# Second bias of an expert network added from rows, and expert 0 left out of the gathered slots, in a fused patch, state-space and expert kernel

## The chip, the cores and the metric

The kernel runs on one core of a Trainium2 chip. The metric is the device time of one execution in microseconds. The kernel before was run three times: median 1464.79 us, from 1464.52 to 1469.24. A profiled execution of it took 1463.54 us.

## The reference, cut to what matters

The input is 16 images, cut into 196 patches each, and 16 texts of 512 vectors. Patches are projected to width 192, a state-space layer runs over the batch axis (16 steps in time for each of the 708 positions), and then every one of the 708 x 16 = 11328 tokens goes through a mixture of nine experts:

```python
xt = x.reshape(-1, d)                                   # after a layer norm
route_prob = softmax(xt @ Ws + bs)
p = max(route_prob); routes = argmax(route_prob)
h = gelu(einsum('td,edf->tef', xt, W1) + b1)            # 192 -> 768
out = einsum('tef,efd->ted', h, W2) + b2                # 768 -> 192
common = out[:, 0, :]
sel = out[t, routes[t], :]
final = where(routes == 0, common * (p / stop_gradient(p)), p * sel + (1 - p) * common)
h = h + final
```

Expert 0 is applied to every token. A token that is routed to expert 0 needs nothing else. All others need their own expert as well, weighted with p.

## The kernel before, in words

The work runs in four stages. Each engine has its own instruction stream, with semaphores between them.

1. **Patches** (to about 120 us). Pixels are loaded, turned and multiplied.
2. **State-space stage** (to about 760 us). 30 groups of 3 tiles; a tile is 128 tokens (8 positions x 16 times). It writes for each token the residual row h and the normalised row, split into a high and a low float16 half, to `ffn_rows`, and the turned normalised columns to `n_cols`. It also writes `routes` and `weights`. Beside it the expert weights are rounded into float16 pairs. L1048 clears `b2h`, L1214 to L1221 make `g_scale_row` and the two float16 halves of both biases, and L631 to L639 pass the halves through memory into `W1E` and `b2h`.
3. **Common stage** (about 760 to 1075 us; `common_pipeline`, L502). Expert 0 for all tokens, 30 groups, in steps. In step n TensorE does the first layer of group n in three pieces (`first_layer`, L1785) and between them the second layer of group n-1, one tile at a time (`second_layer`, L1801). A tile's second layer is 18 products of 192 columns and one more, L1814, which adds b2 by a product of a constant row with `b2h`. ScalarE does the gelu and the high half (L1005, L1008), the vector engine the low half (L1497) and `add_common` (L1506), which adds weight x result to the row h. SyncE's queue moves the data (`common_step`, L684): in step n it loads the columns of group n+1 (L664, L665), stores the finished rows of group n-1 to `ffn_rows` (L682) as soon as the vector engine has done the last tile, waits until that store has landed (L676), because the buffer is the same one, and loads the rows h of group n+1 into it (L677). Steps 18 to 27 are a hardware loop, the others are written out. Beside this the routing is worked out by the vector engine (`route_step`, L1466), POOL (L825 to L830) and TensorE (L1769, L1778): tokens are sorted by expert into slots of 256. In steps 5 to 13 the vector engine marks ten tiles (L1434, L1436), POOL scales the marks (L828, L830), and TensorE sums them one step later (L1778).
4. **Slot stage** (about 1078 us to the end; `slot_pipeline`, L518, written out). 53 slots of 256 tokens of one expert. For slot t POOL issues two indirect gathers of 128 rows from `ffn_rows` (L839); in its order the two scatters of slot s (L847) are followed by the two gathers of slot s+4, in whose buffers the rows of slot s were. TensorE does, in step t, 30 products of 256 columns (L1847, first layer of slot t), 6 transposes for slot t+1 (L1855), and 36 products of 192 columns for slot t-1 (L1867 to L1869), closed by two products of `g_scale_row` with `b2h` (L1871). The vector engine makes the low halves (L1537), copies the transposed rows (L1546, L1547) and mixes (L1553); POOL scatters the result to the output. The 53 is a constant of the program: (11328 + 9 x 255) // 256. Slots with no tokens do all the same work.

```python
def gather(t):
    at_least(pool, mix_done, 2 * (t.n - SLOTS_AT_ONCE + 1))
...
def load_c_rows(group):
    at_least(sp, st_base[group.par], 16 * group.j)
```

## Time and profile before

| what | us |
|---|---|
| median of 3 runs | 1464.79 (1464.52 to 1469.24) |
| the profiled execution | 1463.54 |
| its span, from the first to the last instruction | 1461.8 |
| TensorE busy | 1321.7 (90%) |
| VectorE busy | 1004.7 (69%) |
| ScalarE busy | 875.4 (60%) |
| POOL busy | 749.2 (51%) |

Spans of an engine are the times in which it had an instruction in work. Engine names in the rows are PE (TensorE matmul), PEld (its weight load), DVE (vector), ACT (scalar), POOL (GpSimd) and SPq (the queue of SyncE, from which the transfers are issued). PEclk is the granted clock of TensorE as a share of its full 2.4 GHz. "Idle before, releaser" says how long an engine stood still ahead of an instruction and what came last before it went on. A product that streams 192 columns is shown with 246 ns, but products overlap, so that the distance of their starts, not this time, is what one costs.

### The profile page before, as it was taken

How to read it: one execution, taken by the hardware profiler on the slowest of the kernel's cores; microseconds unless marked ns; L12 is line 12 of the kernel's file. 1: busy time of each engine (PE TensorE's matmuls, PEld its weight loads, DVE VectorE, ACT ScalarE, POOL GpSimd, SP SyncE). 2: the span in 40 equal slices, each digit the busy share in tenths (PEclk: the TensorE clock that was granted, in tenths of full speed). 3: DMA queues.
4: the chain of work that ended last, by engine and by line, in shares of the span. 5: the costliest groups of instructions: out<-in, count | busy, mean ns of one | idle time of the engine just before them, and what ended most of it. 6: DMA issues, size and time to landing. Idle time of an engine off the chain costs nothing.

```text
span 1461.8 us, 34395 instructions
## 1 busy us (share of the span) xinstructions
PE 1321.7 (90%) x11551; PEld 1109.1 (76%) x11551; DVE 1004.7 (69%) x2322; ACT 875.4 (60%) x1610; POOL 749.2 (51%) x848
## 2 busy tenths in 40 slices
PE   5976899898999898999969899999979999999996
PEld 5974677677777676777747677777759999999995
DVE  3765989899999999999825777644425555555553
ACT  2313578788887777887645444545535565655653
POOL 5002577777777777777720355100025565565653
PEclk9997999999999999999969999999989999999998
DMA  8975223333333331222131222233322233223231
GB/s 204 248 193 148 71 65 96 101 103 119 101 96 119 119 105 57 78 81 73 66 116 62 89 84 87 82 100 102 93 81 78 80 88 90 80 83 92 85 89 23
DMA packets 110134, 143.52 MB, mean 98 GB/s; under 512 B 11555, under 2 KB 89230, under 8 KB 109879
## 3 DMA queue, kind: packets, MB, share of 16 engines
q1 hardware_dynamic: 96936, 109.60, 24.8%
q0 software_dynamic: 12992, 32.28, 8.1%
q8 instruction: 74, 1.21, 0.3%
q14 instruction: 52, 0.42, 0.1%
q10 hardware_dynamic: 80, 0.00, 0.0%
HBM read 95.11 MB, written 48.45 MB: 98 GB/s over the span
## 4 chain that ended last, share of the span: by engine, by line
PE 55%; DVE 20%; issue 8%; DMA 7%; ACT 5%; POOL 3%; SPq 1%; DVEq 0%; POOLq 0%; ACTq 0%
PE ps L1847 12%; PE ps L1798 7%; PE ps L1647 5%; PE ps L1867 4%; PE ps L1869 4%; PE ps L1868 4%; DVE arena L1237 3%; PE ps L1669 3%; DMA arena<-in_L_ffn_W_dram 3%; PE ps L1679 2%; PE ps L1811 2%; DMA w_all<-in_x_dram 2%; PE ps L1813 2%; PE ps L1812 2%; DVE arena L1161 2%
## 5 line engine op out<-in xcount | busy, mean ns | idle before, releaser
L1537 DVE SCALAR_TENSOR_TENSOR arena<-arena,g_scale 128x512 f16<-128x512 f32 x159 | 119.3, 750 | 135.6 <-ACT arena L1021 135.6
L839 POOL DMA_INDIRECT arena<-ffn_rows,arena x106 | 109.5, 1033 | 187.6 <-issue 187.3
L1018 ACT ACTIVATE arena<-ps,inv_h 128x512 f32<-128x512 f32 x159 | 107.3, 675 | 155.6 <-PE ps L1847 155.6
L1847 PE MATMUL ps<-arena,w_all 128*128 128x256 f16 x1590 | 186.3, 275 | 1.9 <-DVE arena L1547 1.9
L1497 DVE SCALAR_TENSOR_TENSOR arena<-arena,g_scale 128x768 f16<-128x768 f32 (+1 forms) x90 | 92.8, 1039 | 128.8 <-ACT arena L1008 128.8
L1847 PEld LDWEIGHTS ps<-arena,w_all 128*128 x1590 | 154.9, 98 | 22.8 <-issue 2.3
L847 POOL DMA_INDIRECT out_dram<-arena x106 | 107.6, 1015 | 125.2 <-DVE arena L1553 106.9
L1005 ACT ACTIVATE arena<-ps,inv_h 128x768 f32<-128x768 f32 (+1 forms) x90 | 79.9, 888 | 148.6 <-PE ps L1798 148.6
L1798 PE MATMUL ps<-arena,w_all 128*128 128x384 f16 (+1 forms) x900 | 157.5, 328 | 11.1 <-DMA arena<-n_cols 11.1
L1867 PE MATMUL ps<-w_all,arena 128*128 x636 | 156.5, 246 | 1.0 <-DVE arena L1553 1.0
L1869 PE MATMUL ps<-w_all,arena 128*128 x636 | 156.5, 246 | 0.0
L1868 PE MATMUL ps<-w_all,arena 128*128 x636 | 156.5, 246 | 0.0
L532 POOL TENSOR_TENSOR arena<-arena 128x768 f32<-128x768 f32 x60 | 130.9, 2202 | 45.5 <-DVE arena L1262 45.5
L1669 PE MATMUL ps<-arena 128*128 128x64 f32 x1080 | 136.3, 277 | 0.4 <-DVE arena L532 0.4
L1798 PEld LDWEIGHTS ps<-arena,w_all 128*128 128x128 f16 x900 | 87.1, 98 | 64.4 <-issue 10.6
L1811 PE MATMUL ps<-w_all,arena 128*128 128x192 f16 x534 | 131.3, 246 | 1.4 <-issue 0.8
L1669 PEld LDWEIGHTS ps<-arena 128*128 128x128 f32 x1080 | 131.7, 195 | 0.9 <-DVE arena L532 0.7
L1813 PE MATMUL ps<-w_all,arena 128*128 128x192 f16 x534 | 131.3, 246 | 0.0
L1812 PE MATMUL ps<-w_all,arena 128*128 128x192 f16 x534 | 131.2, 246 | 0.0
L804 POOL TENSOR_TENSOR arena<-arena,D_bc 128x384 f32<-128x384 f32 x90 | 84.5, 965 | 69.8 <-DVE arena L1247 68.5
L1021 ACT ACTIVATE arena<-arena,g_scale 128x512 f16<-128x512 f32 x159 | 114.8, 722 | 5.2
L1237 DVE SCALAR_TENSOR_TENSOR arena<-arena,ps 128x768 f32<-128x768 f32 x120 | 111.3, 944 | 4.0 <-ACT arena L903 3.8
(287 smaller groups left out, 3428.1 us busy)
## 6 DMA issues: line engine op xcount, KB each, us to landing
ffn_rows<-arena SPq DMA_DIRECT2D x30, 576.0 KB, 3.6
arena<-in_txt_dram SPq DMA_DIRECT2D x128, 96.0 KB
arena<-in_L_ffn_W_dram SPq DMA_DIRECT2D x18, 576.0 KB, 6.0
w_all<-in_x_dram SPq DMA_DIRECT2D x16, 588.0 KB
n_cols<-arena SPq DMA_DIRECT2D x30, 288.0 KB, 3.2
arena<-n_cols SPq DMA_DIRECT2D x30, 288.0 KB, 3.1
ffn_rows<-arena SPq DMA_DIRECT2D x29, 289.5 KB, 2.7
arena<-ffn_rows SPq DMA_DIRECT2D x29, 288.0 KB, 2.9
```

Of the source, the lines that this page charges most:

```text
L532: return eng.tensor_tensor(M_all[:, k].rearrange("p h (n j) -> p h n j", j=TIMES), g, d, ALU.mult)
L1237: dve.scalar_tensor_tensor(dst, dst, 1.0, ps[0:n, b:b + 2, 0:384], ALU.add, ALU.mult).then_inc(silu_done, 1)
L1537: dve.scalar_tensor_tensor(g_lo[t.par][:, cs, :], g32[i].rearrange("p (c t) -> p c t", c=2), g_scale[:, 0:1], g_hi[t.par][:, cs, :], ALU.m ...
L1669: last = nc.tensor.matmul(ps[:, Y_BANK[k], h * HEADDIM:(h + 1) * HEADDIM], M_all[:, k, h, :], xs[prv.par][:, k, h * HEADDIM:(h + 1) * HEAD ...
L1798: last = nc.tensor.matmul(o, W[0:n, 0, c * P:(c + 1) * P], r, start=m == 0, stop=m == 4)
L1811: nc.tensor.matmul(o, hi, W2hi[:, 0, c, :], start=c == 0, stop=False)
L1812: nc.tensor.matmul(o, hi, W2lo[:, 0, c, :], start=False, stop=False)
L1813: nc.tensor.matmul(o, lo, W2hi[:, 0, c, :], start=False, stop=False)
L1847: last = nc.tensor.matmul(o, W[0:n, bass.ds(e, 1), c * P:(c + 1) * P], r, start=m == 0, stop=m == 4)
L1867: nc.tensor.matmul(o, hi, wc(W2hi, c), start=c == 0, stop=False)
L1868: nc.tensor.matmul(o, lo, wc(W2hi, c), start=False, stop=False)
L1869: nc.tensor.matmul(o, hi, wc(W2lo, c), start=False, stop=False)
```

## The change

- **b2 by the vector engine.** The products L1814 and L1871 go, with `b2h` and `g_scale_row`. b2 is scaled once and written to memory as float32 rows (9 x 192). Expert 0's row is loaded for all partitions into `b2_common`. In the common stage the vector engine adds weight x b2 to the rows h, three instructions in a step, between the first two low halves. In the slot stage POOL gathers the expert's row for 128 partitions with a third indirect transfer behind the two of `gather`, and the vector engine adds it to the rows, two instructions, ahead of the third low half.
- **Expert 0's tokens.** The common stage's finished rows are stored to the output as well, for every token, one transfer for each tile on SyncE's queue, behind the store of L682. The load of rows (L677) waits for those stores too, and POOL waits for all of them ahead of the first gather. The slot stage then overwrites the rows of all tokens of experts 1 to 8. The sorting is over eight experts, so that there are (11328 + 8 x 255) // 256 = 52 slots.
- SyncE's common steps are all written out instead of a loop for steps 18 to 27.

```diff
-SLOTS = (TOKENS + EXPERTS * (SLOT - 1)) // SLOT
+OWN = EXPERTS - 1
+SLOTS = (TOKENS + OWN * (SLOT - 1)) // SLOT
...
                     sp.wait_ge(bias_v, 4)
-                    for r, (one, two) in enumerate(((b1_hi, b2_hi), (b1_lo, b2_lo))):
-                        sp.dma_start(b1_rows[r].rearrange("(p c) -> p c", c=B1C), one[:, :]).then_inc(st_b, 16)
-                        sp.dma_start(b2_rows[r].rearrange("(p c) -> p c", c=B2R), two[:, :]).then_inc(st_b, 16)
-                    sp.wait_ge(st_b, 64)
+                    for r, half in enumerate((b1_hi, b1_lo)):
+                        sp.dma_start(b1_rows[r].rearrange("(p c) -> p c", c=B1C), half[:, :]).then_inc(st_b, 16)
+                    sp.dma_start(b2_rows.rearrange("e d -> (e d)").rearrange("(p c) -> p c", c=B2R), b2_s[:, :]).then_inc(st_b, 16)
+                    sp.wait_ge(st_b, 48)
...
-                    sp.dma_start(b2h[0:2, :, :].rearrange("a e f -> a (e f)"), b2_rows).then_inc(ld_experts, 16)
+                    sp.dma_start(b2_common[:, :], b2_rows[0:1, :].to_broadcast([P, D])).then_inc(ld_experts, 16)
...
             def load_c_rows(group):
                 dram, rows_ = row_block(group)
                 at_least(sp, st_base[group.par], 16 * group.j)
+                at_least(sp, st_out[group.par], 16 * GT * group.j)
                 sp.dma_start(rows_[:, :, 0:D], dram[:, :, D:2 * D]).then_inc(ld_rows[group.par], 16)
...
+            def store_out(group):
+                for k in range(tiles_of(group)):
+                    tile = group.n * GT + k
+                    n0 = tile * POS_TILE + (N_PATCH if tile < TEXT_TILES else -N_TEXT)
+                    n = POS_TILE if tile < TEXT_TILES else min(POS_TILE, N_PATCH - n0)
+                    sp.dma_start(out[:, n0:n0 + n, :].rearrange("b n d -> n b d"),
+                                 c_rows[group.par][0:n * TIMES, k, 0:D]).then_inc(st_out[group.par], 16)
...
                 if valid(prv):
                     store_base(prv)
+                    store_out(prv)
                 if valid(nxt):
                     load_c_rows(nxt)
-            common_pipeline(sp, common_step)
+            for n in range(-1, GROUPS + 1):
+                common_step(Group(n // 2, n % 2))
...
             pool.wait_ge(st_base[1], 16 * (GROUPS // 2))
+            pool.wait_ge(st_out[0], 16 * GT * (GROUPS // 2))
+            pool.wait_ge(st_out[1], 16 * (GT * (GROUPS // 2) - 1))
...
+                pool.indirect_dma_start(b2_row[t.r], None, b2_rows,
+                                        bass.IndirectOffsetOnAxis(ap=expert_ids[:, t.n:t.n + 1], axis=0),
+                                        bounds_check=EXPERTS - 1, oob_is_err=False).then_inc(f_bias[t.r], 16)
...
-            dve.memset(b2h[:, :, :], 0.0)
...
-                sc.step(dve.tensor_scalar(g_scale_row[:, :], ones[:, :], g_scale[:, :], None, ALU.mult))
+                sc.step(dve.tensor_tensor(out_scale[:, :], g_scale[:, :], scale[:, 3:4], ALU.mult))
...
+                rc.step(dve.tensor_scalar(is_common, routes[:, :], 0.5 - EXPERTS, float(2 * SL * P), ALU.is_lt, ALU.mult))
...
+                rc.link(dve.tensor_tensor(slot, slot, is_common, ALU.add))
...
+                def add_bias():
+                    if not valid(prv):
+                        return
+                    at_least(dve, c_w_done, 2 * (prv.n + 1))
+                    for k in range(tiles_of(prv)):
+                        dve.scalar_tensor_tensor(c_rows[prv.par][:, k, 0:D], b2_common[:, :], c_w[prv.par][:, k:k + 1],
+                                                 c_rows[prv.par][:, k, 0:D], ALU.mult, ALU.add).then_inc(c_bias, 1)
...
                 low_half(0)
+                add_bias()
                 low_half(1)
                 add_common(0)
...
+                if slot_valid(prv):
+                    dve.wait_ge(f_rows[prv.r], 32 * (prv.j + 1))
+                    dve.wait_ge(f_bias[prv.r], 16 * (prv.j + 1))
+                    for k in range(2):
+                        base = tok_row[prv.r][k][:, D:2 * D]
+                        dve.scalar_tensor_tensor(base, b2_row[prv.r], tok_row[prv.r][k][:, 2 * D:ROW_W], base, ALU.mult, ALU.add).then_inc(bias_added, 1)
                 low_half(2)
...
-                    nc.tensor.matmul(o, g_scale_row[:, :], b2h[:, 0, :], start=False, stop=True).then_inc(c2_mm, 1)
+                    last.then_inc(c2_mm, 1)
...
-                    for k in range(2):
-                        nc.tensor.matmul(ps[:, 5 + k, 0:D], g_scale_row[:, :], b2h[:, bass.ds(ep, 1), :], start=False, stop=True).then_inc(two_mm, 1)
+                            if c == FCH - 1:
+                                last.then_inc(two_mm, 1)
```

The routing steps of the vector engine and of TensorE work on 8 x 90 marks in place of 9 x 90, and on 104 half slots in place of 106.

## Rows read from the trace of the kernel before

**Rows 1.** Busy time by stretch; columns PE, PEld, DVE, ACT, POOL, clock, DMA share, GB/s

```profile
965.00:1062.00 97.00, 96.54 (x876) 76.44 (x875) 43.66 (x80) 54.23 (x62) 0.00 (x0) 1.00 0.32 97
1099.00:1451.00 352.00, 348.50 (x3808) 328.23 (x3805) 183.25 (x359) 204.06 (x306) 207.85 (x203) 1.00 0.29 82
```

**Rows 2.** Timeline of TensorE over one slot; start, length, line, tiles, count

```profile
1431.10 0.33 PE L1871 MATMUL ps<-b2h,g_scale_row 128*128 x2
1431.26 3.46 PE L1847 MATMUL ps<-arena,w_all 128*128 128x256 f16 x30
...
1437.87 0.33 PE L1871 MATMUL ps<-b2h,g_scale_row 128*128 x2
```

**Rows 3.** Timeline of POOL in one slot; in brackets idle before, releaser

```profile
1208.62 1.02 POOL L847 DMA_INDIRECT out_dram<-arena  x1 [1.76 <-DVE arena L1553]
...
1212.60 1.02 POOL L839 DMA_INDIRECT arena<-ffn_rows,arena  x1 [0.30 <-issue]
```

**Rows 4.** Timeline of TensorE in the common stage, third bias product of two steps

```profile
994.93 0.25 PE L1814 MATMUL ps<-b2h,g_scale_row 128*128 128x192 f16 x1
...
1004.53 0.25 PE L1814 MATMUL ps<-b2h,g_scale_row 128*128 128x192 f16 x1
```

**Rows 5.** Timeline of SyncE's queue, a written-out step and then a looped step

```profile
917.21 0.39 SPq L682 DMA_DIRECT2D ffn_rows<-arena  x1
...
920.70 0.47 SPq L665 DMA_DIRECT2D arena<-n_cols  x1
...
997.09 0.40 SPq L682 DMA_DIRECT2D ffn_rows<-arena  x1
...
1001.49 0.51 SPq L665 DMA_DIRECT2D arena<-n_cols  x1
```

**Rows 6.** Line L665, its transfers from issue to landing, us

```profile
DMA to landing us min/median/max: 2.5/2.9/4.3
```

**Rows 7.** Line L1798, what its idle time waited for; us in total, times

```profile
  DMA arena<-n_cols: 15.6, 9
```

**Rows 8.** The chain that ended last, from the common stage to the slot stage

```profile
1075.03 2.04 DMA ffn_rows<-arena
```

**Rows 9.** VectorE at the end of a slot; in brackets idle before, releaser

```profile
1436.70 0.75 DVE L1537 SCALAR_TENSOR_TENSOR arena<-arena,g_scale 128x512 f16<-128x512 f32 x1
1438.15 0.74 DVE L1553 SCALAR_TENSOR_TENSOR arena<-ps,arena 128x192 f32<-128x192 f32 x2 [0.71 <-PE ps L1871]
```

**Rows 10.** Timeline of POOL around its one pause in the slot stage

```profile
1276.33 1.02 POOL L847 DMA_INDIRECT out_dram<-arena  x1 [1.79 <-DVE arena L1553]
...
1282.35 1.02 POOL L839 DMA_INDIRECT arena<-ffn_rows,arena  x1 [0.30 <-DVE arena L1553]
...
1287.79 1.02 POOL L839 DMA_INDIRECT arena<-ffn_rows,arena  x1 [0.30 <-issue]
```

**Rows 11.** Waits in the slot stage; us in total, times, longest

```profile
PE ps L1855 <- DMA arena<-ffn_rows,arena: 0.4, 1, 0.4
```

**Rows 12.** Line L585, its issue time on SyncE's queue, nanoseconds

```profile
L585 SPq DMA_DIRECT2D arena<-in_txt_dram x128: 588/589/1934, 102.1 to 587.1; - x128
```

**Rows 13.** DMA issues from 690 us on: count, size of one, median us to landing

```profile
ffn_rows<-arena SPq DMA_DIRECT2D x29, 289.5 KB, 2.7
...
out_dram<-arena POOLq DMA_INDIRECT x106, 2.4
...
ffn_rows<-arena SPq DMA_DIRECT2D x1, 193.0 KB, 2.0
```

**Rows 14.** VectorE in a step that marks places

```profile
894.16 1.59 DVE L1516 TENSOR_SCALAR arena<-weights,neg_inv_out,inv_out 128x3 f32<-128x3 f32 x1
...
900.85 1.02 DVE L1497 SCALAR_TENSOR_TENSOR arena<-arena,g_scale 128x768 f16<-128x768 f32 x1 [2.47 <-ACT arena L1008]
```

**Rows 15.** POOL in the same step

```profile
892.59 3.13 POOL L828 TENSOR_TENSOR arena<-arena 128x1060 bf16<-128x1060 bf16 x1 [4.52 <-DVE arena L1434]
895.82 4.66 POOL L830 TENSOR_SCALAR arena<-arena 128x1060 bf16<-128x1060 bf16 x1
```

More of the change, by code:

```diff
@@ L186, in build_kernel @@
                       for i in range(2)]
-        b2h = sb("b2h", [P, EXPERTS, D], f16)
+        b2_common = sb("b2_common", [P, D])
         B1C, B2R = E1W // P, 16
@@ L288, in build_kernel @@
         mixed = [[ex.take(D) for _ in range(2)] for _ in range(2)]
+        b2_row = [ex.take(D) for _ in range(SLOTS_AT_ONCE)]
         rt = Area(max(co.at, ex.at))
         fE = [rt.take(SLOT // 2).bitcast(f16) for _ in range(2)]
-        onehot = rt.take(EXPERTS * TILES).rearrange("p (e k) -> p e k", e=EXPERTS)
-        running = rt.take(EXPERTS * TILES)
-        no_add = rt.take(EXPERTS * TILES)
-        to_slot = rt.take(EXPERTS * TILES).rearrange("p (e k) -> p e k", e=EXPERTS)
+        onehot = rt.take(OWN * TILES).rearrange("p (e k) -> p e k", e=OWN)
+        running = rt.take(OWN * TILES)
+        no_add = rt.take(OWN * TILES)
+        to_slot = rt.take(OWN * TILES).rearrange("p (e k) -> p e k", e=OWN)
         iota_q = rt.take(P // 2).bitcast(bf16)
@@ L299, in build_kernel @@
         row_p1 = rt.take(1)
-        seg0, count, before, total_e, tiles_e, tile_end, slot0 = [rt.take(EXPERTS) for _ in range(7)]
-        slot, is_pad = [rt.take(TILES) for _ in range(2)]
+        seg0, count, before, total_e, tiles_e, tile_end, slot0 = [rt.take(OWN) for _ in range(7)]
+        slot, is_pad, is_common = [rt.take(TILES) for _ in range(3)]
         slot_q, slot_i = [rt.take(TILES // 2).bitcast(bf16) for _ in range(2)]
@@ L1390, in which_expert @@
                 rc.link(dve.memset(no_add, 0.0))
-                for e in range(EXPERTS):
-                    rc.step(dve.tensor_scalar(onehot[:, e, :], routes[:, :], float(e - EXPERTS), None, ALU.is_equal))
+                for e in range(OWN):
+                    rc.step(dve.tensor_scalar(onehot[:, e, :], routes[:, :], float(e + 1 - EXPERTS), None, ALU.is_equal))
             def count_rows():
@@ L1404, in first_slots @@
                 dve.wait_ge(rt_count, 1)
-                rc.step(dve.tensor_copy(before, ps[:, 6, 0:EXPERTS]))
-                rc.link(dve.tensor_scalar(total_e, ps[:, 6, 16:16 + EXPERTS], float(SLOT - 1), None, ALU.add))
+                rc.step(dve.tensor_copy(before, ps[:, 6, 0:OWN]))
+                rc.link(dve.tensor_scalar(total_e, ps[:, 6, 16:16 + OWN], float(SLOT - 1), None, ALU.add))
                 rc.link(dve.tensor_copy(cnt_i, total_e))
```

48 lines of the change are left out of this document (26 added, 22 removed).

## The prediction

> **What bounds the kernel now.** I read the stages first, then in each of the two that the change touches the engine that never rests, then what stands just behind it.
>
> By stretch [rows 1], TensorE is busy in 96.5 of 97 us of the common stage and in 348.5 of 352 us of the slot stage, at a granted clock of 1.00. POOL has 208 us there, the vector engine 183. So work taken from TensorE shows in the time, as long as nothing else is near. Two things are near.
>
> In the slot stage the two closing bias products start at 1431.10 and again at 1437.87 [rows 2]: a slot lasts 6.77 us. From their start to that of the next 30 products 0.16 us pass, so two bias products cost 0.16 us. POOL [rows 3] starts a slot's first scatter at 1208.62 and its last gather at 1212.60: three steps of 1.33 us, and with the fourth (1.02 and a gap of 0.30) 5.30 us of work. It stood idle for 1.76 us before, of which 0.30 is the gap that every issue has. Its spare time is 1.46 us in a slot: room for one more indirect transfer of 1.33 us and hardly more.
>
> In the common stage a step lasts 9.60 us [rows 4]. Behind it stands SyncE's chain. Columns for the next step are queued behind the load of rows, and that one behind the landing of the store. The store L682 of one looped step is issued at 997.09, the column load L665 at 1001.49 [rows 5], and it lands 2.9 us later [rows 6], at 1004.4. TensorE needs the columns at 1004.61, just behind the product that starts at 1004.53 [rows 4]. The cover is 0.2 us in a path that spans two steps (19.2 us). Where it is gone already, TensorE waits for these columns: 15.6 us in nine places [rows 7], the first at the stage's start.
>
> **Slot stage, part by part.** One slot fewer takes away 6.77 us. The two bias products take away 0.16 us in each of 52, so by TensorE alone a slot would last 6.61 and the stage 52 x 6.61 = 343.7 us in place of 53 x 6.77 = 358.8. Two additions on the vector engine come in. Bounds for one: above, the 0.75 us of L1537, 512 wide with both inputs in SBUF; below, its share by width, 0.28 [rows 9]. I take 0.39, near the 0.37 that each of the pair L1553 takes [rows 9]. They stand before the third low half, which ends at 1437.45; the mix starts only at 1438.15 after an idle time of 0.71 [rows 9]. The 0.78 us fills that gap to within 0.1 us, and the low half is not needed by TensorE before the next slot. Nothing on the path; without that cover it would be 0.1 to 0.5 us at the mix, which only starts the scatter.
>
> The third gather of a slot is on POOL. At the steady rate its cycle is 5.30 + 1.33 = 6.63 us. After POOL's one pause it worked without rest: from 1282.35 to 1287.79 four steps took 5.44 us [rows 10], 1.36 each, so five take 6.80. With five transfers POOL is never at rest, which is like those rows, yet most steady ones last 1.33. I take 6.70. This is above TensorE's 6.61: **POOL becomes the bound by 0.09 us a slot**. For 48 slots it is 4.3 us (4 slots are gathered ahead). To this comes the pause: the gather at 1282.35 is 2.0 us behind 1276.33 + 3.98, and TensorE waited 0.4 us for it [rows 11]. So gathers come some 1.6 us before they are needed. This slack now goes once, and what is behind it is not made good: 4.3 + 2.0 - 1.6 = 4.7 us. The stage lasts 343.7 + 4.7 = 348.4 in place of 358.8 + 0.4: **-10.8 us**. With 6.63 it is -14.2, with 6.80 -6.0, without a pause and all in the slack -15.5. The bias rows are needed a whole slot after the gathered tokens, so where they land costs nothing.
>
> **Common stage.** TensorE loses three products of 0.08: 9.36 in place of 9.60. The vector engine has three additions more, 1.2 us of a step in which it works 4.3 of 9.6 us (43.66 of 97.00) [rows 1]; they delay the second low half by some 0.4 us and not the third, behind which the store waits. SyncE's queue issues three stores to the output behind L682, in the access pattern of L585: 0.59 us each [rows 12], 0.63 with the gap. The last is issued 0.43 + 2 x 0.63 = 1.69 us behind L682. Its landing is not in the trace. A scatter of as much data lands in 2.4 us, its own issue included; 289.5 KB take 2.7 and 193 KB 2.0 [rows 13], which drawn on to 96 KB gives 1.3. If the four stores share the engines at 0.7 us for 96 KB, all are down at 2.7 + 2.1 = 4.8. So the load of rows waits until 3.0, or 4.8, in place of 2.7. I take 3.8: **1.1 us later** (0.3 to 2.1), because the issue of the third store overlaps with the first one's transfer.
>
> By the Trainium skill (page "DMA: Bandwidth & Descriptors", section on the anatomy of one DMA) a transfer has a fixed cost of some 2 us whatever its size. That would put the landing at about 1.69 + 2.2 = 3.9 us, an estimate by that page, and the delay at 1.2; rows 13 show less for 193 KB (2.0 in all).
>
> Against this stands the writing-out of the loop: 3.49 us from store to column load in place of 4.40 [rows 5], 0.9 less. Two bias products less ahead of the third piece give 0.16. The path is then 19.0 - 0.9 - 0.2 + 1.1 = 19.0 us for two steps, 9.5 each. So about ten regular steps gain 0.1 each (-1.1 us) where the products would give 0.24. In steps before 18, which are written out already, four waits of TensorE for columns grow by 0.9 to 1.1, two of them on one path (+2.7), and steps in between without a wait gain 0.24 (-1.5 with the last steps). The first looped steps lose a wait of 0.5 us and a late landing (-0.9).
>
> The eight marking steps are on a chain over vector engine, POOL and TensorE. There L1516, three numbers wide, takes 1.59 us and ends as L828 does [rows 14, 15]: the two engines hold each other up. Their marks shrink by 2% and two products go (-0.2 us a step), three additions come into just this place. Bounds: -0.2, and +0.9 (all three delay the third low half). I take +0.1, as the vector engine waits 2.47 us for ScalarE ahead of the third low half [rows 14], which covers the 1.2 us: +0.8. The stage: **0 us** (-5, if all is covered, to +8).
>
> **The rest.** Between the stages POOL waits for the last store, 2.04 us [rows 8]; now two more follow it, of 0.63 each, and land about as the single one: **+1.1** (0.5 to 2). The first gathers are delayed only from the second slot on, which has time. Clearing `b2h`, one product of the scale row and two short operations on b2's halves go, all beside the load of pixels or one long step: **-0.3** (0 to -1).
>
> **Sum.** -10.8 + 0 + 1.1 - 0.3 = -10.0 us. The profiled execution, 1463.54, would be 1453.5; the median of the runs shown is 1.25 above it, so 1454.8.
>
> **The rivals.**
>
> *All is covered* (chance 0.13). The stores land early and POOL keeps its 1.33 us with the pause in the slack. Then -5 - 15.5 + 0.8 - 0.5: about -20, 1445. For it: TensorE alone is full in both stages. Against it: the cover is 0.2 us in one stage, nothing in the other.
>
> *The output stores block the columns* (0.16). They land at 4.8 us or later. One more microsecond costs half in the ten regular steps, and all of it at the four places that wait already, 9 us together. With 2.1 in place of 1.1 the result is 1464, no change. For it: SyncE's queue is in order and its cover small. Against it: stores of three times the size land in 2.7 us [rows 13].
>
> *POOL is held up by the added additions* (0.06), and the kernel is slower. What L1516 shows [rows 14, 15] would then hold for gathers: each of two additions keeps POOL waiting for its 0.39 us, the cycle is 6.70 + 0.78 = 7.48, and 48 x 0.78 = 37 us come on top: 1492. It decides from a cycle of 6.91 on (no gain), 7.00 for slower. Against it: the gather at 1212.60 takes 1.02 us whatever two-input work L1537 does beside it, and the steady scatters as well. The Trainium skill (page "SBUF — State Buffer", section "Who interferes with whom") says that a vector instruction with two SBUF inputs contends with a GpSimd instruction that reads SBUF and not with one that only writes. By that rule this case hangs on what an indirect issue reads.
>
> **How the numbers follow.** The forecast, with POOL just the bound and SyncE's gain and loss in balance, has 0.65. A measurement of this kernel can tell 0.3%, 4.4 us, from no change: faster means below 1460.4. The bounds of its terms reach from 1447 to 1462; with parts of the two rivals beside it the range is 1446.5 to 1462. Faster: 0.65 + 0.13 + 0.03 of the second rival, 0.81. Same: 0.13. Slower: 0.06.
>
> **What would show it.** In the slot stage POOL's waits for the mix (1.76 us a slot) shrink to the 0.30 of an issue, and TensorE waits for gathered rows in small pieces; a slot lasts 6.65 to 6.75 us. If it lasts 6.61 with POOL resting, the first rival holds; if indirect issues last longer than 1.1 us, the third. In the common stage the load of rows is issued 3.8 us behind L682 and regular steps last 9.5. Above 9.8 the second rival holds. The step that I trust least is that landing.

## The result and the profile after

The changed kernel takes 1509.53 us (median, 1506.79 to 1511.85), the kernel before 1466.9 us beside it (1464.52 to 1469.24): the ratio is 1.0295, interval 1.0277 to 1.0312. It is slower by 43 us. The forecast was 1454.8 us, with a range of 1446.5 to 1462, so the time moved the other way. The profiled execution took 1509.93 us, with a span of 1508.2 in place of 1461.8.

The 46.4 us between the two spans, stage by stage (read from the first product of the common stage, the first gather and the first transposes of the slot stage; predicted values behind):

| stretch | before | after | difference | predicted |
|---|---|---|---|---|
| start to first common product | 760.7 | 762.4 | +1.7 | -0.3 |
| first common product to first gather | 317.4 | 342.1 | +24.7 | +1.1 |
| of this, last store of rows to first transposes | 7.8 | 9.4 | +1.6 | +1.1 |
| first transposes of the slot stage to the end | 379.0 | 398.9 | +19.9 | -10.8 |

(The third row overlaps the two beside it. The sum is that of the first, second and fourth, 46.3; 0.1 lies between gather and transposes.)

Two stages lost about 20 us each, so I read them apart. **The stages by stretch**, as start:end, length, then busy time and instructions of PE, PEld, DVE, ACT, POOL, then granted clock, DMA share, GB/s. The kernel before, its common stage:

```profile
760.70:1075.00 314.30, 298.88 (x2685) 235.91 (x2685) 183.05 (x311) 160.55 (x180) 62.32 (x18) 0.99 0.28 88
```

The kernel after, its common stage, a steady piece of it, and the slot stage:

```profile
762.40:1100.00 337.60, 301.72 (x2596) 231.55 (x2596) 210.84 (x401) 160.65 (x180) 58.72 (x18) 0.97 0.35 107
...
965.00:1065.00 100.00, 89.54 (x764) 67.62 (x762) 50.34 (x109) 48.80 (x54) 0.00 (x0) 0.97 0.38 115
1110.00:1497.00 387.00, 354.18 (x3718) 322.31 (x3718) 218.78 (x466) 208.25 (x312) 295.58 (x253) 0.98 0.37 87
```

TensorE rested 0.5 us in 97 before [rows 1] and now rests 10.5 in 100. In the slot stage it rests 33 of 387 us, where it rested 3.5 of 352. In the whole common stage its idle time went from 15.4 to 35.9 us, and its busy time from 298.9 to 301.7, although the 90 bias products of 0.08 us are gone. So the 23.3 us by which this stretch grew are 20.5 more of waiting, 7.2 saved, and a remainder of 10.0 by which the other products were slower.

**The waits** from 700 us to the end, each as idle time, number, longest; PE is the product itself, PEld the loading of its weights, and the two overlap:

```profile
PEld ps L1894 <- DMA arena<-ffn_rows,arena: 40.4, 37, 2.6
PE ps L1894 <- DMA arena<-ffn_rows,arena: 39.9, 35, 9.9
PE ps L1837 <- DMA arena<-n_cols: 31.9, 16, 4.9
```

The third of these waits in the kernel before:

```profile
PE ps L1798 <- DMA arena<-n_cols: 11.1, 6, 4.9
```

TensorE's products wait for columns in 16 places, not 6, and for 31.9 us, not 11.1. ([Rows 7] count the waits of the weight loads with them; so counted it is 50.9 us in 26 places in place of 15.6 in 9.) For gathered rows the products wait 39.9 us. Of this 9.9 is the first wait, between the stages, and 30.0 us in 34 places is in the slot stage, where it was 0.4 in one [rows 11].

**SyncE's queue in the common stage** (L689 was L682, L697 the new stores, L684 was L677, L670 was L665):

```profile
1049.40 0.36 SPq L689 DMA_DIRECT2D ffn_rows<-arena  x1
1049.81 1.93 SPq L697 DMA_DIRECT2D out_dram<-arena  x3
1053.95 0.36 SPq L684 DMA_DIRECT2D arena<-ffn_rows  x1
1054.35 0.49 SPq L670 DMA_DIRECT2D arena<-n_cols  x1
1054.88 0.51 SPq L671 DMA_DIRECT2D arena<-n_cols  x1
```

The load of rows is issued 4.55 us behind the store (4.53 to 4.68 in the four steps ahead of it), not 3.8. The three issues take 0.64 each, as was foreseen. **TensorE's first products** of three steps show what follows:

```profile
972.92 5.11 PE L1837 MATMUL ps<-arena,w_all 128*128 128x384 f16 x20 [4.46 <-DMA arena<-n_cols]
...
1038.05 3.44 PE L1837 MATMUL ps<-arena,w_all 128*128 128x384 f16 x20 [1.10 <-DMA arena<-n_cols]
...
1057.99 3.44 PE L1837 MATMUL ps<-arena,w_all 128*128 128x384 f16 x20 [1.04 <-DMA arena<-n_cols]
```

Two regular steps last 1057.99 - 1038.05 = 19.94 us, against 19.2 before and 19.0 predicted. Steps further ahead waited longer, and there the same 20 products take 5.11 us in place of 3.44: the wait costs its own length and 1.7 us behind it. The stretches that hold such steps show a granted clock of 0.92 (760 to 835 us) and 0.96 (835 to 925), where it was 0.96 and 1.00 before. Five steps have such slow products, and together they lose 8.1 us by it, most of the remainder of 10.0.

**POOL in the slot stage.** Steps of a slot are two scatters (L870), two gathers of tokens (L859) and the new gather of bias rows (L862). Start, length, what it is, and the idle time before it:

```profile
1233.41 1.00 POOL L870 DMA_INDIRECT out_dram<-arena  x1 [0.30 <-issue]
1234.72 2.39 POOL L859 DMA_INDIRECT arena<-ffn_rows,arena  x1 [0.30 <-issue]
1237.42 1.02 POOL L859 DMA_INDIRECT arena<-ffn_rows,arena  x1 [0.31 <-issue]
1238.74 1.00 POOL L862 DMA_INDIRECT arena<-b_rows,arena  x1 [0.30 <-issue]
1240.04 1.02 POOL L870 DMA_INDIRECT out_dram<-arena  x1 [0.30 <-issue]
1241.37 1.01 POOL L870 DMA_INDIRECT out_dram<-arena  x1 [0.30 <-issue]
1242.68 2.36 POOL L859 DMA_INDIRECT arena<-ffn_rows,arena  x1 [0.31 <-issue]
```

POOL has no rest, and one gather lasts 2.4 us in place of 1.02. From gather to gather it is 7.96 us here. The group of all these gathers (shortest, median, longest in ns) shows how they spread:

```profile
L859 POOL DMA_INDIRECT arena<-ffn_rows,arena x104: 994/1051/2402, 1104.5 to 1481.0; - x104
```

Half are unharmed, and 41 of 104 last over 1.3 us. Over all indirect issues of POOL, those of 1.12 us and more last 38.5 us longer than at 1.03 each; this sum is called the excess below. **The vector engine beside the long gather** (L1585 are the additions, L1569 the low half, L1592 the mix):

```profile
1234.60 0.27 DVE L1579 COPY arena<-ps 64x256 f16<-64x256 f16 x1
1234.80 0.73 DVE L1585 SCALAR_TENSOR_TENSOR arena<-arena 128x192 f32<-128x192 f32 x2
1235.45 0.73 DVE L1569 SCALAR_TENSOR_TENSOR arena<-arena,g_scale 128x512 f16<-128x512 f32 x1
1236.12 0.73 DVE L1592 SCALAR_TENSOR_TENSOR arena<-ps,arena 128x192 f32<-128x192 f32 x2
```

Two additions and the third low half have both inputs in SBUF and run back to back from 1234.80 to 1236.18. I call such a row of instructions without a gap a train. The gather that starts at 1234.72 ends at 1237.11, 0.93 us behind that train. The other long ones read alike: an issue that lasts 1.72 us, 2.07 us or 1.28 us (a scatter) starts when the train has 0.80, 1.15 or 0.38 us left. So in this kernel a held issue lasts what is left of the train and 0.9 us. Of the gathers 46 start on the train or up to 0.10 us ahead of it, and 45 are held. The mix, with one input in PSUM, holds none. That two additions cost POOL 0.78 us each slot by their own length was the third rival's price; the train costs nothing in one slot and up to 1.4 in another, and a slot lasts 7.42 us on average (1121.87 to 1485.27 over 49 slots), nearly the 7.48 of that rival.

### The profile page after: what moved, and what is told of

Same layout as the page of the kernel before. It is cut to its first block, busy times and chain, and to the rows that moved or that the text cites. A ratio compares the mean times of both kernels' runs of the same rounds, so it can differ in the third digit from the quotient of the medians.

```text
span 1508.2 us, 34141 instructions
## 1 busy us (share of the span) xinstructions
PE 1319.9 (88%) x11284; PEld 1090.2 (72%) x11284; DVE 1061.1 (70%) x2507; ACT 871.7 (58%) x1604; POOL 831.8 (55%) x896
## 4 chain that ended last, share of the span: by engine, by line
PE 34%; DVE 20%; DMA 17%; issue 13%; POOL 6%; ACT 5%; SPq 3%; DVEq 0%; POOLq 0%; ACTq 0%
DMA arena<-ffn_rows,arena 7%; PE ps L1837 6%; PE ps L1686 5%; DVE arena L1259 3%; DMA arena<-n_cols 3%; POOL arena L859 3%; PE ps L1708 3%; PE ps L1718 3%; DMA out_dram<-arena 3%; DMA arena<-in_L_ffn_W_dram 2%; PE ps L1908 2%; PE ps L1906 2%; PE ps L1907 2%; POOL out_dram L870 2%; DVE arena L1183 2%
## 5 line engine op out<-in xcount | busy, mean ns | idle before, releaser
L859 POOL DMA_INDIRECT arena<-ffn_rows,arena x104 | 141.1, 1357 | 200.9 <-DMA out_dram<-arena 169.4
L1569 DVE SCALAR_TENSOR_TENSOR arena<-arena,g_scale 128x512 f16<-128x512 f32 x156 | 116.4, 746 | 138.4 <-ACT arena L1044 138.4
L1837 PE MATMUL ps<-arena,w_all 128*128 128x384 f16 (+1 forms) x900 | 164.5, 338 | 32.0 <-DMA arena<-n_cols 31.9
L1886 PE MATMUL ps<-arena,w_all 128*128 128x256 f16 x1560 | 182.8, 275 | 1.9 <-DVE arena L1579 1.9
L538 POOL TENSOR_TENSOR arena<-arena 128x768 f32<-128x768 f32 x60 | 130.9, 2201 | 46.3 <-DVE arena L1284 46.3
L870 POOL DMA_INDIRECT out_dram<-arena x104 | 109.0, 1048 | 47.6 <-issue 29.9
## 6 DMA issues: line engine op xcount, KB each, us to landing
ffn_rows<-arena SPq DMA_DIRECT2D x29, 289.5 KB, 2.7
```

The costliest lines, as they stand in the source:

```text
L859: pool.indirect_dma_start(tok_row[t.r][k], None, ffn_rows, bass.IndirectOffsetOnAxis(ap=row_ids[:, i:i + 1], axis=0), bounds_check=ROWS - ...
L870: pool.indirect_dma_start(out_rows, bass.IndirectOffsetOnAxis(ap=out_ids[:, i:i + 1], axis=0), mixed[t.par][k], None, bounds_check=TOKENS ...
L1837: last = nc.tensor.matmul(o, W[0:n, 0, c * P:(c + 1) * P], r, start=m == 0, stop=m == 4)
L1886: last = nc.tensor.matmul(o, W[0:n, bass.ds(e, 1), c * P:(c + 1) * P], r, start=m == 0, stop=m == 4)
```

## The experiments

The two theories that I took to the chip: **H**, the additions hold POOL's issues, and POOL without rest hands that on to TensorE; **S**, the stores to the output delay the columns queued behind them. Rivals were that the third gather is simply too much for POOL, that the additions cost in the common stage, and that the writing-out of SyncE's steps or the length of the train decides. The table has the measured medians, the ratio to the kernel before on the same chip with its interval, and from the profile: first common product to first gather, first transposes to the end, token gathers over 1.3 us (of 104, or 106 in the kernel before and in e6), and the excess. Kernels e1, e2, e10 and e13 leave out a part of the arithmetic, as said at each.

| kernel | median | ratio | common | slot | long | excess |
|---|---|---|---|---|---|---|
| before | 1466.9 | 1 | 317.4 | 379.0 | 0 | 0.4 |
| after | 1509.53 | 1.0295 (1.0277 to 1.0312) | 342.1 | 398.9 | 41 | 38.5 |
| e1 no additions | 1468.55 | 0.9998 (0.9977 to 1.0018) | 336.3 | 363.5 | 0 | 1.4 |
| e2 no third gather | 1473.8 | 1.0054 (1.0037 to 1.0072) | 339.7 | 370.6 | 34 | 42.1 |
| e3 additions in PSUM | 1470.85 | 1.0032 (1.0014 to 1.005) | 341.5 | 366.7 | 1 | 3.9 |
| e4 columns first | 1478.48 | 1.0068 (1.0051 to 1.0085) | 311.3 | 406.3 | 45 | 45.9 |
| e5 e3 and e4 | 1445.88 | 0.9856 (0.9834 to 0.9877) | 311.0 | 367.6 | 1 | 4.1 |
| e6 before, columns first | 1459.52 | 0.9971 (0.9953 to 0.9988) | 315.1 | 379.6 | 0 | |
| e7 products, columns first | 1457.0 | 0.9949 (0.993 to 0.9968) | 318.3 | 372.1 | 0 | |
| e8 additions moved up | 1469.67 | 1.0021 (1.0002 to 1.0041) | 339.9 | 363.5 | 0 | 1.7 |
| e9 e4 and e8 | 1441.33 | 0.9832 (0.9809 to 0.9855) | 311.0 | 363.5 | 0 | 3.0 |
| e10 no output stores | 1478.72 | 1.0093 (1.0065 to 1.0121) | 311.1 | 398.8 | 44 | 39.3 |
| e11 products, old order | 1477.94 | 1.0089 (1.006 to 1.0117) | 337.7 | 371.9 | 0 | |
| e12 additions moved down | 1471.48 | 1.0031 (1.0011 to 1.0051) | 339.7 | 365.1 | 1 | 3.7 |
| e13 one SBUF input | 1475.08 | 1.0071 (1.0051 to 1.0092) | 339.6 | 373.1 | 13 | 9.9 |

A profiled execution is up to 8 us above its kernel's median, so spans and medians are not mixed below. The common stage is the same in seven of these kernels (after, e1, e2, e3, e8, e12, e13), and it lasts from 336.3 to 342.1 us in them: differences of a few us between two profiles tell nothing there.

The times expected were too high for six of the thirteen: e1, e2, e3 and e4 came out 3 to 9 us below their ranges, e5 1 us and e11 just below. e8 was missed by more, and e13 had more long gathers and a longer slot stage than expected. What the theories said of the gathers and stages is what tells them apart below.

### The slot stage

**e1, the additions dropped, the third gather kept.** The experts' own b2 is left out of the slots.

```diff
-                    for k in range(2):
-                        base = tok_row[prv.r][k][:, D:2 * D]
-                        dve.scalar_tensor_tensor(base, b2_row[prv.r], ..., base, ALU.mult, ALU.add)
...
```

> The changed kernel without the two vector additions of a slot; the third gather stays, and the experts' own b2 is left out of the slot stage. Theory 1 (a POOL issue that starts while the vector engine runs instructions with two SBUF inputs back to back waits for the end of that train): no issue lasts longer than 1.3 us, POOL's five take 6.65 to 6.7 us, slots last about 6.65, the slot stage falls by 28 to 32 us and the time to 1477 to 1482. Theory 2 (five issues and the larger traffic of the queue make the gathers late, whatever the vector engine does): gathers stay at 1.5 to 2.4 us, and the time stays above 1500.

No gather is long any more, and the stage lasts 363.5 us:

```profile
L859 POOL DMA_INDIRECT arena<-ffn_rows,arena x104: 995/1020/1220, 1100.4 to 1440.9; - x104
```

379.0 - 15.5 = 363.5 is what the prediction gave for a stage that TensorE alone sets. It fell by 35.4 us, not by the 28 to 32 expected. Five indirect issues in a slot cost it nothing. The rival "too much for POOL" is out.

**e2, the third gather dropped, the additions kept** (they add expert 0's row in place of the slot's own).

> The changed kernel without the third gather; the two additions stay and take the row of expert 0 in place of the expert's own. Theory 1: first gathers of 1.4 to 2.4 us stay in the trace wherever their start falls on the train of additions and low half, but POOL has 1.3 us of rest in a slot to take them, so TensorE waits little: slots of 6.6 to 6.75 us, time 1477 to 1484. Theory 2: long gathers vanish with the third one, same time. What tells them apart is the length of the gathers: a share of them above 1.4 us by theory 1, none by theory 2.

```profile
L859 POOL DMA_INDIRECT arena<-ffn_rows,arena x104: 994/1045/2365, 1100.1 to 1443.7; - x104
...
1253.51 2.32 POOL L859 DMA_INDIRECT arena<-ffn_rows,arena  x1 [0.31 <-issue]
...
1256.61 1.02 POOL L867 DMA_INDIRECT out_dram<-arena  x1 [0.78 <-DVE arena L1588]
```

34 gathers are held, up to 2.37 us, with a larger excess than in the changed kernel, and yet the stage lasts 370.6 us. Behind a long gather POOL still rests 0.78 us for the mix: the 1.46 us of rest [rows 3] takes most of the hold up. The holds cost 7.1 us here (370.6 against e1's 363.5) and 35.4 with the third gather. So the full loss needs both parts of the change, the additions that make issues long and the third gather that takes the rest away. Only e1 and e2 together tell this.

**e3, the same additions on the products' result in PSUM**, behind the products and ahead of the mix: one input is in PSUM.

```diff
+                        dve.tensor_tensor(ps[:, 5 + k, 0:D], ps[:, 5 + k, 0:D], b2_row[prv.r], ALU.add)
                         dve.scalar_tensor_tensor(mixed[prv.par][k], ps[:, 5 + k, 0:D], ...)
```

> The changed kernel with the same bias rows gathered, but added to the products in PSUM ahead of the mix: as many additions, with one SBUF input each. Theory 1: they hold nothing up, gathers last 1.02 to 1.1 us, slots 6.65, time 1477 to 1482. Theory 2, and a theory 3 that it is the vector engine's 0.8 us more work as such: the time stays above 1500.

One gather is long, the excess is 3.9 us, the stage 366.7 us. All arithmetic of the change is there. But this edit moves the additions too, so it did not yet tell inputs from place.

**e8, the additions as they are, but ahead of the first low half** in place of the third.

> The changed kernel with the two additions of a slot moved ahead of the first low half, so that at most two or three instructions with two SBUF inputs follow each other in place of a train of 1.4 us. If the length of the train sets what an issue waits for: no gather above 1.9 us, excess of all issues halved from 38 us, slot stage 370 to 388, time 1481 to 1498. If it is the sum of such instructions that counts, wherever they stand: 1505 to 1512.

I expected part of the hold to stay, and it went: 1469.67 us, no long gather, 363.5 us for the stage. The rows of POOL and, below, of the vector engine (the additions are L1577 here):

```profile
1236.52 1.04 POOL L859 DMA_INDIRECT arena<-ffn_rows,arena  x1 [0.30 <-issue]
1237.88 1.01 POOL L859 DMA_INDIRECT arena<-ffn_rows,arena  x1 [0.31 <-issue]
1239.19 1.00 POOL L862 DMA_INDIRECT arena<-b_rows,arena  x1 [0.30 <-issue]
1240.50 1.02 POOL L870 DMA_INDIRECT out_dram<-arena  x1 [0.30 <-issue]
...
1243.13 1.04 POOL L859 DMA_INDIRECT arena<-ffn_rows,arena  x1 [0.30 <-issue]
```

```profile
1236.64 0.75 DVE L1569 SCALAR_TENSOR_TENSOR arena<-arena,g_scale 128x512 f16<-128x512 f32 x1 [0.58 <-ACT arena L1044]
...
1237.97 0.75 DVE L1569 SCALAR_TENSOR_TENSOR arena<-arena,g_scale 128x512 f16<-128x512 f32 x1
...
1239.75 0.74 DVE L1577 SCALAR_TENSOR_TENSOR arena<-arena 128x192 f32<-128x192 f32 x2
```

POOL's cycle is 1243.13 - 1236.52 = 6.61 us, just TensorE's. The two-input work of the vector engine falls inside issues that are under way (at +0.12, +0.09 and +0.56 us) and ends by the time the next one starts (1240.49 against 1240.50). With this phase nothing is held, and as POOL and TensorE both have 6.61 us the phase stays.

**e12, the additions behind the third low half**, the train as long as in the changed kernel, with the low half ahead.

> The changed kernel with the two additions of a slot behind the third low half in place of ahead of it. The train of instructions with two SBUF inputs is as long (1.4 us) and starts at the same time. If its length and place are what counts: gathers of up to 2.4 us, slot stage 390 to 405, time 1500 to 1512. If an issue is held only where an addition, not a low half, starts within 0.1 us behind its own start: hardly a gather above 1.3 us, 1468 to 1480.

```profile
L859 POOL DMA_INDIRECT arena<-ffn_rows,arena x104: 995/1034/1630, 1101.6 to 1443.9; - x104
...
1240.43 1.01 POOL L859 DMA_INDIRECT arena<-ffn_rows,arena  x1 [0.31 <-issue]
```

The theory that the length of the train decides has fallen: 1471.48 us, with one long gather. It is not that gathers now miss the train. As many meet it as in the changed kernel, 47 and 46, and only 3 last over 1.12 us, where 45 did. In 18 of them the low half has 0.1 us left at the start and the first addition starts 0.01 to 0.07 us behind it, and none of them lasts over 1.08 us; a nineteenth, whose addition starts with it, lasts 1.63. That speaks against the other theory as well, though its numbers came out: an addition within 0.1 us behind the start is not enough to hold a gather. What is left is the order inside the train: additions with a low half behind them hold, a low half with additions behind it hardly does.

**e13, the additions in the old place, with zeros in PSUM in place of the b2 rows as first input** (the experts' own b2 is left out; the instruction count stays).

```diff
-dve.scalar_tensor_tensor(base, b2_row[prv.r], weight, base, ALU.mult, ALU.add)
+dve.scalar_tensor_tensor(base, ps[:, 4, 384:480].unsqueeze(1).to_broadcast([P, 2, 96]), weight, base, ALU.mult, ALU.add)
```

> The changed kernel with the two additions of a slot in their place, ahead of the third low half, as wide and as many, but adding zeros from PSUM in place of the gathered rows (the experts' own b2 is left out of the slot stage): one SBUF input each. TensorE's transposes wait in addition for additions that were done a slot before. If two SBUF inputs are what holds an issue: no train longer than one low half (0.75 us), no gather above 1.75 us and few above 1.3, slot stage 363 to 370, 1468 to 1480. If it is the place of the additions, whatever they read: some 40 of 104 gathers above 1.3 us, slot stage 398, above 1500.

```profile
L859 POOL DMA_INDIRECT arena<-ffn_rows,arena x104: 994/1045/1715, 1100.7 to 1451.0; - x104
...
1303.12 1.71 POOL L859 DMA_INDIRECT arena<-ffn_rows,arena  x1 [0.30 <-issue]
```

```profile
1302.53 0.73 DVE L1586 SCALAR_TENSOR_TENSOR arena<-ps,arena 128x192 f32<-128x192 f32 x2
1303.18 0.73 DVE L1570 SCALAR_TENSOR_TENSOR arena<-arena,g_scale 128x512 f16<-128x512 f32 x1
```

13 gathers are long, at most 1.72 us. This one ends at 1304.83, 0.92 us behind the low half (1303.91). The others show what the additions lost with their second SBUF input:

```profile
1126.69 1.01 POOL L859 DMA_INDIRECT arena<-ffn_rows,arena  x1 [0.31 <-issue]
...
1126.74 0.72 DVE L1586 SCALAR_TENSOR_TENSOR arena<-ps,arena 128x192 f32<-128x192 f32 x2
```

From 0.09 us ahead of the first addition to 0.03 us behind its start, 30 gathers start here and none is held. In the changed kernel 12 gathers start in such a place, and 11 of them are held for the whole train, up to 2.40 us. So the second SBUF input of the additions is what these long holds need. It is not the whole account: eight of the 13 long gathers start 0.01 to 0.06 us ahead of the low half, while the second one-input addition is still running, and they last 1.63 to 1.71 us. Where the vector engine's copies (L1579 above) stand ahead of the low half instead, it starts 0 to 0.10 us behind 215 gathers in all these kernels, and none of them lasts over 1.05 us.

### The common stage

**e4, the columns of the step after next queued ahead of the wait for the stores.**

```diff
-                if valid(nxt):
-                    load_cols(nxt)
                 if valid(prv):
                     store_base(prv)
                     store_out(prv)
+                if group.n < 0:
+                    load_cols(nxt)
+                if valid(group.shift(2)):
+                    load_cols(group.shift(2))
                 if valid(nxt):
                     load_c_rows(nxt)
```

> The changed kernel with one change of order in SyncE's queue: the columns of group n+2 are loaded behind the stores and ahead of the wait for their landing, not behind it. If the landing of the output stores is what the common stage lost its 23 us to: TensorE's waits for columns vanish, regular steps last 9.36 to 9.45 us, marking steps no longer than before, the stage loses 20 to 28 us and the time is 1482 to 1490. If it is the additions or the traffic: under 8 us come back.

```profile
992.28 0.37 SPq L689 DMA_DIRECT2D ffn_rows<-arena  x1
992.69 1.93 SPq L697 DMA_DIRECT2D out_dram<-arena  x3
994.67 0.46 SPq L670 DMA_DIRECT2D arena<-n_cols  x1
995.18 0.50 SPq L671 DMA_DIRECT2D arena<-n_cols  x1
996.97 0.37 SPq L684 DMA_DIRECT2D arena<-ffn_rows  x1
```

```profile
PE ps L1839 <- DMA arena<-n_cols: 9.2, 5, 4.8
```

```profile
761.30:1068.00 306.70, 293.14 (x2596) 230.00 (x2596) 212.41 (x401) 160.60 (x180) 60.16 (x18) 0.98 0.40 117
```

The load of rows is still issued 4.7 us behind the store, and the vector engine waits for these rows 2.9 us in the whole stage. A step lasts 9.36 us (992.28 to the next store at 1001.64), TensorE's own time. The stage goes from 342.1 to 311.3 us, and the busy time from 301.7 to 293.1. The products that were slow behind a wait are fast again: 8.6 of the 10 us belonged to the waits.

**e10, the stores to the output left out, with the waits for them** (expert 0's tokens are missing in the output), old order.

> The changed kernel without the output stores of the common stage (the tokens of expert 0 are left out of the output), in the old order. It keeps the three additions of a step. If the stores' landing is the whole loss: the common stage is at or below that of before (308 to 316 us to the first gather, before 317), the path from store to column load 3.5 us, and the time 1475 to 1485. If the additions cost something in the marking steps: 318 to 325.

```profile
993.00 0.36 SPq L688 DMA_DIRECT2D ffn_rows<-arena  x1
995.41 0.36 SPq L683 DMA_DIRECT2D arena<-ffn_rows  x1
...
996.35 0.45 SPq L671 DMA_DIRECT2D arena<-n_cols  x1
```

Without them the load of rows is issued 2.41 us behind the store and the stage lasts 311.1 us: the wait for the stores costs 31 us against that, and its removal is enough without any change of order. SyncE's steps are all written out here as well, so the writing-out is not what the stage lost its time to.

**e11, the output stores and 52 slots, with the biases still by products**, old order, and **e7, the same with the columns first.**

> Output stores and 52 slots, both biases by products, columns behind the wait as in the changed kernel. By the path of two steps (18.9 + 2.0 us later landing): the common stage takes 340 to 344 us to the first gather like the changed one, since there the products' 0.24 us a step are not what bounds it; slot stage 372; time 1478 to 1484. If the additions had a part in the common stage's loss, it is 330 to 336 and the time under 1476.

> Expert 0's tokens stored by the common stage and 52 slots, with columns ahead of the wait, but both biases by products of TensorE as before: POOL has four issues, the vector engine no addition. Slots of 6.77 us, one fewer: slot stage 372; common stage 313 to 318. Together 1452 to 1460. If it is faster than the kernel with both repairs, the bias on the vector engine is worth nothing anywhere.

Old order 1477.94, columns first 1457.0 us; first product to first gather 337.7 and 318.3. No bias is on the vector engine here and no gather is held, and still the stores cost the common stage 19.4 us by their place in the queue. e11's 337.7 lies between the two ranges that were expected (340 to 344, and 330 to 336 if the additions had a part). It lies inside the 336.3 to 342.1 of the kernels that have the additions, so it shows no part of theirs and can't exclude a small one; the comparison of e7 with e10 says more. e7's stage is 7.2 us longer than e10's 311.1, which is its 90 products of 0.08. So the additions that stand in for these products, all three in each step of e10 and the marking steps among them, cost the common stage nothing that shows.

**e6, the kernel before with the columns first only.**

> The kernel before with the columns queued ahead of the wait and nothing else. Its waits for columns in written-out and looped steps (about 6 us without the first) vanish: 2 to 6 us less, 1459 to 1464. If the same 20 us and more came back here, the reordering would be worth as much without the output stores, and the stores would not be what the changed common stage lost its time to.

The order alone gives the kernel before 0.3%, by its median, and its common stage is 2.3 us shorter, which is within the spread of that stage. With the stores it is worth 19 us (e11 to e7) or 31 (after to e4).

### Both together

**e5, e3 and e4 in one kernel**, and **e9, e4 and e8 in one.**

> The changed kernel with both repairs: columns ahead of the wait, and the slots' bias rows added in PSUM. If the two losses are separate, the stages are those of the two kernels that had one repair each: common stage 311 us from its first product to the first gather, 367 from the first slot's transposes to the end; together about 1447 to 1455, some 1% below the kernel before. If they only trade (earlier columns load the DMA engines that the gathers need), the slot stage stays above 375 and the time near 1462.

> Columns ahead of the wait, and the slots' additions ahead of the first low half. If the stages add up again: 311 us from the common stage's first product to the first gather, 363.5 from the first slot's transposes to the end, so about 4 us below the version with the additions in PSUM: 1440 to 1444. If the slots fall into the other rhythm, with issues held, as the phase at which they start is another one: 1455 or more.

e5: 1445.88. e9: 1441.33 us, 0.9832 of the kernel before (0.9809 to 0.9855), with the whole of the change's arithmetic. It is the fastest of all, and its slot stage reads:

```profile
1110.00:1430.00 320.00, 316.53 (x3436) 295.79 (x3435) 201.91 (x429) 189.12 (x284) 240.55 (x234) 1.00 0.40 96
```

TensorE is busy in 316.5 of 320 us, as before the change, at a clock of 1.00, and the longest gather lasts 1.20 us. Taken singly, e3's repair lowers the ratio by 0.026 and e4's by 0.023, both together by 0.044: the two losses are nearly independent. What they share is on the side of the slots, whose stage grew from 398.9 to 406.3 us when e4 alone was applied.

## Why the prediction was wrong

**TensorE's own time: right.** Slots of 6.61 and steps of 9.36 us were foreseen, and e8 and e4 show both. The common stage's -5 us "if all is covered", with 0.8 between the stages behind it, is -6.4 in e9 up to the first gather.

**The slot stage: the step that failed is the rejection of the rival "POOL is held up".** It was given 0.06 because the gather at 1212.60 [rows 3] lasts 1.02 us with a two-input instruction beside it. That instruction starts 0.08 us behind the gather. The row did not show what an issue meets that starts while such an instruction runs. In the kernel before only 8 of 212 issues did, and two of them were held, to 1.31 and 1.10 us. The additions ahead of the third low half made a train of 1.4 us, and in POOL's full cycle 78 of 260 issues start while a two-input instruction runs. Nor would the row have covered the additions if the order were the same: the longest holds of all, 2.3 us and more, are mostly of gathers that start up to 0.08 us ahead of the first addition. The rival's price, 7.48 us a slot, was near the 7.42 measured, though it came by another sum.

The row was also read past a stronger one: L1516 and L828 ending together [rows 14, 15] had shown that these two engines hold each other up. By the Trainium skill (page "SBUF — State Buffer", section "Who interferes with whom") a vector instruction with two SBUF inputs contends with GpSimd instructions that read SBUF, one with fewer, outside its two-port modes, does not, and the order of issue decides who is blocked. On the inputs the traces agree (none of 30 gathers held at the start of e13's additions, 11 of 12 at that of the changed kernel's; the mix holds none). On the order they agree for the low half behind other work (+0.12 us, 1.04 us in e8). By the starts that the profile shows they do not agree for the additions, which start 0.08 us behind the gather at 1234.72 and hold it to 2.39.

**POOL's cycle was mis-sized too, on the other side.** Taken as 6.70, with bounds of 6.63 and 6.80, it is no longer than TensorE's 6.61 in e8, and the stage is 15.5 us shorter than before, not 10.8. The 1.36 us steps behind the pause [rows 10] had held issues among them (1.10 at 1285.01) and were no measure of a full POOL.

**The common stage: the term that failed is the landing.** The load of rows was put 3.8 us behind the store, the middle of 3.0 and 4.8; it is 4.53 to 4.68. The issues were right (0.64 us each, foreseen 0.63). The sum counted from the start of the last issue. Counted from its end, one rule fits both kernels: in e10 the only store's issue ends at 993.36 and the next goes out 2.05 us later; here the fourth ends at 1051.74 and it is 2.21. The foreseen end of the last issue, 1.69 + 0.59 = 2.28 us, and these 2.1 would have given 4.4. What I derived for the landing from sizes [rows 13] was beside the point: four stores with 577 KB in all are down 2.21 us behind the last issue, and one with half as much 2.05 behind its own. The fixed cost of some 2 us by the Trainium skill (page "DMA: Bandwidth & Descriptors", section "Anatomy of one DMA — SWDGE (gpsimd) path"), which the text set against rows 13, gave 3.9 by the same wrong start. That section's figure is for transfers issued by GpSimd, and these stores are issued by SyncE; their 2.05 us behind the issue, with the data of 289.5 KB in it, is close to it.

The way from landing to path held: with 1.9 us in place of 1.1 the prediction's sum gives 19.8 for two steps, and it is 19.94. Steps of 9.97 us are above the 9.8 that was given as the sign of the rival "the output stores block the columns", though the landing stayed short of the 4.8 in its condition. The text had priced that rival at less than half its cost: it took 9 us for one microsecond more, and the stage grew by 23.3 where nothing was forecast.

**What was not priced at all: the clock behind a wait.** [Rows 1] shows a clock of 1.00 because TensorE never waited there. In the changed kernel's trace the next 20 products take 4.9 to 5.1 us behind each of the four waits of 2.6 us and more, between the 3.44 at 2.4 GHz and the double at 1.2. Around 2.0 us it goes either way: 5.11 behind 2.04, 3.44 behind 2.13 and, before, behind 2.02. Even longer waits do not always bring it: the other runs have 3.44 behind waits of 2.65 (e8), 2.98 (e1) and 3.57 us (e2). So the length of the wait alone does not decide. Of the 23.3 us the five slow steps are 8.1, and e4 gives 8.6 back. Two marking steps last 23.5 to 24.0 us where they lasted 22.0 to 22.9.

**The rest.** Between the stages +1.6 (foreseen +1.1, 0.5 to 2): right. The start +1.7 in place of -0.3: the first common product stands at 759.8 to 764.1 us in the profiles of these kernels, so one execution of each can't tell it from chance.

**What stays open.** That the additions hold POOL's issues is shown by e1, and by e13 that their second SBUF input matters; how the hold comes about is not shown. Three things would have to be explained: why the additions, 0.04 to 0.08 us behind the start of a gather, hold it while a low half behind the copies at the same distance does not; why the low half holds a gather from 0.06 us behind when additions stand ahead of it, be it with one SBUF input; and why the same three instructions with the low half first (e12) hold 3 of 47. And how the phase of POOL against the train is set: the 41 of 104 were not derived.

## What to carry to other kernels

That an engine's instruction was not slowed by one beside it tells nothing until you know which of the two started first: look for the rows in which it started second, and when there are none, keep the rival. Even then the row speaks for that instruction alone: the low half beside a gather did nothing, and the additions in its place held it. When you give an engine with indirect transfers its last bit of spare time, ask what used to be absorbed there: as many held issues cost 7 us with that rest and 35 without it. On an in-order queue, put what somebody needs soon ahead of any wait for a landing, and count a landing from the end of the last issue.

## What the runs showed of the hardware

- An indirect issue of 128 rows lasts 1.00 to 1.05 us with 0.30 between two. In the changed kernel one that is held ends 0.9 us behind the last of a run of vector instructions with two SBUF inputs (two additions, then a low half), whatever of that run was left: 1.28, 1.72, 2.07 and 2.39 us were 0.38, 0.80, 1.15 and 1.47 and 0.9. With one input of the additions in PSUM, none of 30 gathers is held at the start of that run, where 11 of 12 were. With the low half ahead of the additions, 3 of 47 gathers are held in place of 45 of 46.
- Moving 0.75 us of vector work took the time from 1509.5 to 1469.7 us (by two low halves, e8) or 1471.5 (by one, e12), with the same instructions on each engine.
- A store on SyncE's queue is seen as landed 2.05 us behind the end of its issue, and four of 289.5 and three times 96 KB 2.2 us behind the end of the last.
- The first 20 products of a step take 3.44 us behind a wait of 1.1 us and 5.11 behind one of 4.46. In between both are seen: 5.11 behind 2.04, and 3.44 behind 2.98 (e1) and 3.57 (e2).
